# W's last quarter, the mask, the projection's order and ScalarE's sums moved in a two-layer graph kernel

## The chip, the cores and the metric

One core of a Trainium2 chip. The metric is the device time of one execution in microseconds; of several executions the median is given. The engines are TensorE (PE), VectorE (DVE), ScalarE (ACT), GpSimd (POOL) and SyncE (SP, here only a DMA queue); ScalarE too issues DMAs, in the order of its own list of instructions.

## The reference

96 nodes with 1024 features each, 3168 edges, all in float32. A layer of graph-masked attention, a residual with layer norm, a graph attention layer (GAT), and a second residual with layer norm:

```python
q, k, v = x @ wq.T + bq, x @ wk.T + bk, x @ wv.T + bv
q2, k2, v2 = q @ wiq.T + biq, k @ wik.T + bik, v @ wiv.T + biv   # then split in 16 heads of 64
mask = full(-inf); mask[src, dst] = softplus(edge_type_weights)[edge_type - 1]   # last edge wins
attn = softmax(q2 @ k2.T / 8 + mask)
x = layernorm(x + (attn @ v2) @ wo.T + bo)
h = x @ W
e = exp(-leaky_relu((h @ a_l)[src] + (h @ a_r)[dst], 0.1))
x = layernorm(x + elu(segment_sum(e * h[dst], src) / (segment_sum(e, src) + 1e-5)))
```

The eight weights of 1024 x 1024 (4 MB each, seven of the attention layer and W of the GAT layer) are nearly all of the 34 MB that are read.

## The kernel before

**The stream.** The seven weights of the attention layer are read as 28 tiles of 256 rows (1 MB), four to a weight, in the order wq, wk, wiq, wik, wv, wiv, wo: tiles 16 to 19 are wv's, 20 to 23 wiv's, 24 to 27 wo's. Each tile has four bands of 32 partitions. SyncE issues bands 0 and 1, one tile after another; ScalarE issues bands 2 and 3 at fixed places of its list (`LOADS_AT`, and written out by hand from tile 25 on). A tile goes into one of six `raw` buffers, so its load waits until the tile six before it is transposed. VectorE transposes each tile in two halves (L635) from `raw` to `wt`; TensorE then takes it: `column_products` (L908) up to tile 19, `row_products` (L922) with v for tiles 20 to 23, `project` (L1013) for tiles 24 to 27. W is loaded in four quarters by column into `gat_w_sb`, each behind a tile of the list `GAT_W_AFTER` on both queues.

**VectorE's list.** A `for` over the tiles transposes each one, and other work stands behind certain tiles: the mask's building from the counted edges (`read_count`, `build_mask`, L672 to L685) behind tile 17, `mask_scores` (L692, L697) behind tiles 17, 18, 20 and 21, `scale_probs` behind 21, 22 and 23, `evacuate_oT` (L745, it waits for `mix_heads` of TensorE) behind 24 and 26. Then follow `products_with_a((6, 7))` (L728; one product of W's columns with a, and its sum, for two of W's eight row blocks), `residual_1`, the statistics of the first layer norm (L704 to L708), and the rest of the GAT layer.

**GpSimd's list** from tile 17 on: when all quarters of W are there, 14 products of W's row blocks with one half of a (L445), in three buffers in turn, then `wsum`, the sum of W's row blocks (L447, L449), and then the power for the first layer norm (L457). The fourth product and every later one waits until ScalarE has summed the product three before it.

**ScalarE's list** evacuates TensorE's results (`evacuate`, L494; it waits for the tile's products), issues its bands, does the softmax's exponentials of one bank of four heads (`exps`, L503) and sums the products of GpSimd (`add_up`, L512). Behind tile 19 the order is written out by hand, with `evacuate_probsT` (L529) and `evacuate_v2` (L535), which waits for the second or fourth tile of wiv's products.

**TensorE's list** behind the tiles 20 to 23: transposes of the probabilities, `mix_heads(0)` and `mix_heads(1)` (attention times v2), and `project(t, g, js)`, which multiplies wo's tile t by half g of the mixed heads. Half 1 waits for the second `evacuate_oT`. Before, all of half 0 is done first, then all of half 1. Behind it stand the GAT layer's products with W, the transposes of y (L1092), the logits and the aggregation.

Of the kernel before, what the change touches and what calls it, by code (L numbers as in the profile page):

```python
# [30 lines left out]
def build(nc, x, src, dst, edge_type_5, etw, wq, bq, wk, bk, wv, bv, wiq, biq, wik, bik, wiv, biv, wo, bo,  # L31
# [23 lines left out]
    POOL_TURNS = 14  # L55
# [5 lines left out]
    TPM = F // TR  # L61
# [3 lines left out]
    T_WQ, T_WK, T_WIQ, T_WIK, T_WV, T_WIV, T_WO = [TPM * m for m in range(7)]  # L65
    BANDED_OUT = (T_WQ, T_WK, T_WV, T_WO)

    GAT_W_AFTER = (14, 15, 16, 17)

    BANK_ORDER = (0, 2, 1, 3)  # L70

# [6 lines left out]
    EDGES_AT = 12  # L78
# [18 lines left out]
    with ctx:  # L97
# [362 lines left out]
        def _(act):  # L460
# [77 lines left out]
            for tile in range(T_WIV):  # L538
                evacuate(tile, tile)
                if tile == 2:  # L540
                    act.wait_ge(edge_psum, 1)
                    nc.scalar.activation(edge_cols[:, :, :], misc[3][0:EP, 0:4 * EC].rearrange(
                        "p (k c) -> p k c", k=4), ACT.Copy).then_inc(edge_cols_ready, 1)
                if tile == GAT_A_AT:
                    act.wait_ge(gat_a_psum, 1)
                    nc.scalar.activation(gat_a_cols[:, :], wide[1][:, 0:NA], ACT.Copy).then_inc(gat_a_cols_ready, 1)
                for unit in LOADS_AT.get(tile, ()):
                    load(act, unit, ODD_BANDS)
                if tile == 3:
                    act.wait_ge(edge_cols_ready, 1)  # L550
                    act.wait_ge(pool_const, 1)
                for g in DST_GROUPS.get(tile, ()):
                    place_dst(g)
                if tile == 10:

                    act.wait_ge(etw_pre, 1)
                    link(nc.scalar.activation(etw_a[:, :], etw_a[:, :], ACT.Exp))
                    nc.scalar.activation(etw_a[:, :], etw_a[:, :], ACT.Ln, bias=1.0).then_inc(etw_ln, 1)
                if tile in (16, 17):
                    add_up((tile - 16,))  # L560
                if tile == 18:
                    exps(0)
                    add_up((2,))
            exps(2)
            load(act, T_WO + 1, ODD_BANDS)
            add_up((3,))
            exps(1)
            add_up((4,))
            exps(3)
            load(act, T_WO + 2, ODD_BANDS)  # L570
            add_up((5,))
            evacuate_probsT((0, 2))
            evacuate_v2(0)
            load(act, T_WO + 3, ODD_BANDS)
            add_up((6, 7, 8))
            evacuate_probsT((1, 3))
            add_up((9,))
            evacuate_v2(1)
            add_up(range(10, POOL_TURNS))
            act.wait_ge(mean_psum, 1)  # L580
            nc.scalar.activation(mean_rows[:, :], misc[1][:, 0:N], ACT.Copy).then_inc(mean_rows_ready, 1)
            act.wait_ge(rstd_ready, 1)
# [26 lines left out]
        def _(dve):  # L609
# [150 lines left out]
            for tile in range(1, TILES):  # L760
                transpose_tile(tile)
                if tile == ETW_AT:
                    dve.wait_ge(etw_in, 16)
                    nc.vector.scalar_tensor_tensor(out=etw_a[:, :], in0=etw_all[:, :], scalar=-1.0,
                                                   in1=etw_all[:, :], op0=ALU.mult, op1=ALU.min
                                                   ).then_inc(etw_pre, 1)
                    dve.wait_ge(xT_ready, 2)
                if tile in SPREAD_AT:
                    side = SPREAD_AT.index(tile)
                    dve.wait_ge(gat_a_cols_ready, 1)  # L770
                    nc.vector.transpose(gat_a_all[:, side, :].rearrange("p (m r) -> p m r", r=32),
                                        gat_a_cols[:, side * NA // 2:(side + 1) * NA // 2].rearrange(
                                            "p (m r) -> p m r", r=1).to_broadcast([P, NA // 2, 32])
                                        ).then_inc(gat_a_spread, 1)
                if tile == 6:
                    dve.wait_ge(edge_cols_ready, 1)
                    dve.wait_ge(pool_const, 1)
                for g in KEYS_AT.get(tile, ()):
                    compare_keys(g)
                if tile == EDGES_AT + 1:  # L780
                    soften_weights()
                if tile == EDGES_AT + 2:
                    read_edges()
                if tile == EDGES_AT + 5:
                    read_count()
                    build_mask()
                if tile == MASK_AT[0]:
                    dve.wait_ge(mask_ready, 1)
                if tile in MASK_AT:
                    mask_scores(BANK_ORDER[MASK_AT.index(tile)])  # L790
                for b in SCALES_AT.get(tile, ()):
                    scale_probs(b)
                if tile == 24:
                    evacuate_oT(0)
                if tile == 26:
                    evacuate_oT(1)
            products_with_a((6, 7))
            residual_1(0)
# [66 lines left out]
        def _(pe):  # L865
# [173 lines left out]
            pe.wait_ge(probsT_ready, 4)  # L1039
            project(0, 0, (0, 1))  # L1040
            mix_heads(1)
            for t in range(1, TPM):
                project(t, 0, (0, 1))
            pe.wait_ge(oT_ready, 2)
            for t in range(TPM):
                project(t, 1, (0, 1))

            def graph_products(part, ks):
# [97 lines left out]
```

## Time and profile before

| | us |
|---|---|
| median of 3 runs | 145.68 (144.73 to 146.08) |
| profiled execution | 144.87 |
| its span | 143.1 |
| TensorE busy | 126.6 (88%) |
| VectorE busy | 106.3 (74%) |
| GpSimd busy | 77.0 (54%) |
| ScalarE busy | 53.2 (37%) |

The span is that of the instructions; the 1.8 us beside it are the start and the end of the execution. Busy shares are means over stages: to about 100 us the DMA engines move some 350 GB/s, and behind about 108 us nearly nothing. TensorE's granted clock was full but for one stretch behind 80 us.

### The profile page before, as it was taken

How to read it: one execution, taken by the hardware profiler on the slowest of the kernel's cores; microseconds unless marked ns; L12 is line 12 of the kernel's file. 1: busy time of each engine (PE TensorE's matmuls, PEld its weight loads, DVE VectorE, ACT ScalarE, POOL GpSimd, SP SyncE). 2: the span in 40 equal slices, each digit the busy share in tenths (PEclk: the TensorE clock that was granted, in tenths of full speed). 3: DMA queues.
4: the chain of work that ended last, by engine and by line, in shares of the span. 5: the costliest groups of instructions: out<-in, count | busy, mean ns of one | idle time of the engine just before them, and what ended most of it. 6: DMA issues, size and time to landing. Idle time of an engine off the chain costs nothing.

```text
span 143.1 us, 3920 instructions
## 1 busy us (share of the span) xinstructions
PE 126.6 (88%) x1598; PEld 113.5 (79%) x1598; DVE 106.3 (74%) x207; ACT 53.2 (37%) x158; POOL 77.0 (54%) x76
## 2 busy tenths in 40 slices
PE   5959989899999799999996599999988999999920
PEld 5848979698899799999995599777677998877810
DVE  0456558579999999954189999999789965755462
ACT  3201211437774311211113317994985400163210
POOL 6997499999300076000009990797599998100010
PEclk9999999999999999999999789999999999999997
DMA  3999999999999999999999999999940000000003
GB/s 113 249 303 335 339 299 347 335 343 348 350 348 351 349 347 352 346 352 347 347 351 347 349 350 275 304 344 347 298 107 10 5 0 5 0 0 0 0 0 110
DMA packets 36298, 34.71 MB, mean 243 GB/s; under 512 B 3104, under 2 KB 36072, under 8 KB 36280
## 3 DMA queue, kind: packets, MB, share of 16 engines
q1 hardware_dynamic: 18134, 17.54, 40.6%
q10 hardware_dynamic: 17602, 16.82, 38.6%
q8 instruction: 12, 0.20, 0.6%
q0 software_dynamic: 544, 0.12, 0.5%
q14 instruction: 6, 0.05, 0.1%
HBM read 34.06 MB, written 0.39 MB: 241 GB/s over the span
## 4 chain that ended last, share of the span: by engine, by line
DMA 30%; PE 23%; DVE 19%; issue 18%; SPq 3%; ACTq 2%; ACT 1%; POOLq 0%; POOL 0%; DVEq 0%
DVE wt L635 11%; DMA raw<-in_L_gnn_wv 10%; DMA raw<-in_L_gnn_wk 9%; PE acc L908 9%; PE wide L922 7%; DMA raw<-in_L_gnn_wo 6%; DMA raw<-in_L_gnn_wq 5%; PE misc L1013 5%; DVE scratch L646 4%; SPq L326 2%; ACTq L318 2%; SPq L307 1%; PE acc L1052 1%; DVE wide L674 1%; DVE small L704 1%
## 5 line engine op out<-in xcount | busy, mean ns | idle before, releaser
L635 DVE STREAM_TRANSPOSE wt<-raw 128x1024 f32<-128x1024 f32 x56 | 66.7, 1224 | 17.8 <-DMA raw<-in_L_gnn_wv 7.1
L908 PE MATMUL acc<-xT,wt 128*64 128x96 f32 (+1 forms) x576 | 42.3, 266 | 6.4 <-DVE wt L635 6.3
L908 PEld LDWEIGHTS acc<-xT,wt 128*64 128x64 f32 (+1 forms) x576 | 39.8, 162 | 9.4 <-issue 5.1
L445 POOL TENSOR_TENSOR wa_prod<-gat_w_sb,gat_a_all 128x1024 f32<-128x1024 f32 x10 | 21.7, 2185 | 22.7 <-DMA gat_w_sb<-in_L_gnn_W 19.4
L922 PE MATMUL wide<-wt,vT 128*96 128x256 f32 x64 | 14.4, 380 | 0.0
L908 PE MATMUL acc<-qT,wt 128*64 128x96 f32 (+1 forms) x192 | 13.2, 258 | 0.8 <-ACT q2T L494 0.8
L908 PEld LDWEIGHTS acc<-qT,wt 128*64 128x64 f32 (+1 forms) x192 | 12.6, 155 | 1.2 <-ACT q2T L494 0.9
L908 PE MATMUL acc<-kT,wt 128*64 128x96 f32 (+1 forms) x192 | 13.1, 257 | 0.0
L908 PEld LDWEIGHTS acc<-kT,wt 128*64 128x64 f32 (+1 forms) x192 | 12.7, 155 | 0.2
L512 ACT ACTIVATE wa_prod<-wa_prod 128x1024 f32<-128x1024 f32 x10 | 10.5, 1054 | 6.2 <-POOL wa_prod L445 6.2
L922 PEld LDWEIGHTS wide<-wt,vT 128*96 128x96 f32 x64 | 10.2, 163 | 3.2
L1013 PE MATMUL misc<-qT,wt 128*64 128x96 f32 x256 | 11.2, 247 | 1.1 <-issue 0.7
L1013 PEld LDWEIGHTS misc<-qT,wt 128*64 128x64 f32 x256 | 10.7, 137 | 1.6 <-issue 0.8
L445 POOL TENSOR_TENSOR scratch<-gat_w_sb,gat_a_all 128x1024 f32<-128x1024 f32 x4 | 8.7, 2187 | 3.8 <-ACT scratch L512 3.7
L518 ACT ACTIVATE apart<-node_ids,edge_cols 128x96 f32<-128x96 f32 x25 | 7.2, 363 | 8.8 <-issue 5.7
L457 POOL TENSOR_TENSOR small<-small 96x1 f32<-96x1 f32 x2 | 1.1, 568 | 16.8 <-DVE small L708 16.8
L432 POOL TENSOR_SCALAR edge_work<-edge_work 128x25 f32<-128x25 f32 x1 | 0.3, 295 | 13.8 <-DVE scratch L646 13.8
L646 DVE SCALAR_TENSOR_TENSOR scratch<-misc,edge_cols,later 128x128 f32<-128x128 f32 x25 | 7.1, 342 | 0.0
L449 POOL TENSOR_TENSOR wsum<-wsum,gat_w_sb 128x384 f32<-128x384 f32 x6 | 6.4, 1074 | 0.5
L429 POOL TENSOR_SCALAR probs<-probs 128x2400 bf16<-128x2400 bf16 x1 | 6.3, 6298 | 0.1
L503 ACT ACTIVATE probs<-probs,small 96x96 f32<-96x96 f32 x16 | 5.8, 361 | 1.5 <-issue 1.5
L494 ACT ACTIVATE k2T<-acc,biasT 128x96 f32<-128x96 f32 x8 | 2.3, 335 | 10.2 <-PE acc L908 10.2
(171 smaller groups left out, 171.1 us busy)
## 6 DMA issues: line engine op xcount, KB each, us to landing
raw<-in_L_gnn_wq SPq DMA_DIRECT2D x17, 128.0 KB, 7.3
raw<-in_L_gnn_wiq SPq DMA_DIRECT2D x8, 256.0 KB, 11.2
raw<-in_L_gnn_wiq ACTq DMA_DIRECT2D x8, 256.0 KB, 11.5
raw<-in_L_gnn_wik SPq DMA_DIRECT2D x8, 256.0 KB, 10.9
raw<-in_L_gnn_wik ACTq DMA_DIRECT2D x8, 256.0 KB, 11.5
gat_w_sb<-in_L_gnn_W ACTq DMA_DIRECT2D x8, 256.0 KB, 12.0
gat_w_sb<-in_L_gnn_W SPq DMA_DIRECT2D x8, 256.0 KB, 12.4
raw<-in_L_gnn_wv ACTq DMA_DIRECT2D x8, 256.0 KB, 12.0
```

Of the source, the lines that this page charges most:

```text
L318: queue.dma_start(to[:, j], rows[j, :, :, 256 * a:256 * a + 256]).then_inc(first_in[tile][j], 16)
L429: nc.gpsimd.tensor_scalar(src_hot, src_hot, 0.0, None, ALU.is_equal).then_inc(src_hot_ready, 1)
L445: nc.gpsimd.tensor_tensor(products[turn % 3], w_cols[:, k, :], gat_a_all[:, side, :], ALU.mult).then_inc(wa_prod_ready, 1)
L449: ins = nc.gpsimd.tensor_tensor(wsum[:, :], wsum[:, :], w_cols[:, k, 0:3 * P], ALU.add)
L503: nc.scalar.activation(probs[:, hh, :], probs[:, hh, :], ACT.Exp, bias=col(NMAX + 4 * b + slot_of(hh)), accum_out=col(ROWSUM + 4 * b + slo ...
L512: nc.scalar.activation(products[turn % 3], products[turn % 3], ACT.Copy, accum_out=wa[:, k, side:side + 1]).then_inc(wa_ready, 1)
L518: last = nc.scalar.activation(apart[:, j, :], node_ids[:, :], ACT.Square, scale=-1.0, bias=edge_cols[:, 1, DG * g + j:DG * g + j + 1])
L635: nc.vector.transpose(o, i).then_inc(wt_ready, 1)
L646: last = nc.vector.scalar_tensor_tensor(out=junk[0:EP, at + j * EP:at + (j + 1) * EP], in0=misc[g % 4][0:EP, j * EP:(j + 1) * EP], scalar= ...
L908: last = nc.tensor.matmul(acc[turn % 2][c:c + cols, j * N:(j + 1) * N], wt[:, slot, at:at + cols], rhs[:, k, :], start=(k == 0), stop=(k = ...
L922: last = nc.tensor.matmul(wide[t // 2][0:N, (t % 2) * TR:(t % 2 + 1) * TR], vT[:, k, :], wt[:, slot, k * TR:(k + 1) * TR], start=(i == 0), ...
L1013: last = nc.tensor.matmul(misc[2 + t // 2][c:c + PROJECT_COLS, i * N:(i + 1) * N], wt[:, tile % NWT, at:at + PROJECT_COLS], oT[:, k, :], s ...
```

## The change

W's last quarter goes behind tile 18 instead of 17 on both queues. VectorE builds the mask behind tile 16 instead of 17, and evacuates the second half of the mixed heads behind tile 25 instead of 26. TensorE projects tile by tile: half 0 and half 1 of a tile follow each other. ScalarE's first sum stands behind tile 18 instead of 16; the other sums, the exponentials, the evacuations and the loads of tiles 26 and 27 stand in another order.

```diff
-    GAT_W_AFTER = (14, 15, 16, 17)
+    GAT_W_AFTER = (14, 15, 16, 18)
...
-                if tile in (16, 17):
-                    add_up((tile - 16,))
                 if tile == 18:
                     exps(0)
-                    add_up((2,))
+                    add_up((0,))
             exps(2)
+            add_up((1,))
             load(act, T_WO + 1, ODD_BANDS)
+            exps(1)
+            add_up((2,))
+            evacuate_v2(0)
+            load(act, T_WO + 2, ODD_BANDS)
+            exps(3)
             add_up((3,))
-            exps(1)
+            load(act, T_WO + 3, ODD_BANDS)
             add_up((4,))
-            exps(3)
-            load(act, T_WO + 2, ODD_BANDS)
-            add_up((5,))
             evacuate_probsT((0, 2))
-            evacuate_v2(0)
-            load(act, T_WO + 3, ODD_BANDS)
-            add_up((6, 7, 8))
+            add_up((5, 6))
+            evacuate_v2(1)
             evacuate_probsT((1, 3))
-            add_up((9,))
-            evacuate_v2(1)
-            add_up(range(10, POOL_TURNS))
+            add_up(range(7, POOL_TURNS))
...
-                if tile == EDGES_AT + 5:
+                if tile == EDGES_AT + 4:
                     read_count()
                     build_mask()
...
-                if tile == 26:
+                if tile == 25:
                     evacuate_oT(1)
...
             project(0, 0, (0, 1))
             mix_heads(1)
-            for t in range(1, TPM):
+            project(1, 0, (0, 1))
+            pe.wait_ge(oT_ready, 2)
+            project(0, 1, (0, 1))
+            project(1, 1, (0, 1))
+            for t in (2, 3):
                 project(t, 0, (0, 1))
-            pe.wait_ge(oT_ready, 2)
-            for t in range(TPM):
                 project(t, 1, (0, 1))
```

## Rows read from the trace of the kernel before

**Rows 1.** VectorE in order of time: start, duration (us), line, operation, count, idle before

```profile
72.24 2.37 DVE L635 STREAM_TRANSPOSE wt<-raw 128x1024 f32<-128x1024 f32 x2 [3.66 <-DMA raw<-in_L_gnn_wv]
74.54 0.21 DVE L684 TENSOR_SCALAR absentT<-wide 96x96 f32<-96x96 f32 x1
...
77.68 0.75 DVE L692 SCALAR_TENSOR_TENSOR probs<-misc,mask 96x96 f32<-96x96 f32 x4
...
78.94 2.36 DVE L635 STREAM_TRANSPOSE wt<-raw 128x1024 f32<-128x1024 f32 x2
...
82.43 4.61 DVE L635 STREAM_TRANSPOSE wt<-raw 128x1024 f32<-128x1024 f32 x4
```

**Rows 2.** SyncE's DMA issues; then issue to landing of tiles 18, 19, 20 (last column)

```profile
61.21 2.74 SPq L326 DMA_DIRECT2D gat_w_sb<-in_L_gnn_W  x2
63.99 5.61 SPq L307 DMA_DIRECT2D raw<-in_L_gnn_wv  x4
...
raw<-in_L_gnn_wv SPq DMA_DIRECT2D x1, 256.0 KB, 12.8
...
raw<-in_L_gnn_wv SPq DMA_DIRECT2D x1, 256.0 KB, 12.9
...
raw<-in_L_gnn_wiv SPq DMA_DIRECT2D x2, 128.0 KB, 10.5
```

**Rows 3.** TensorE in order of time: tiles 17, 18 and 19, 20 to 22, probabilities, mix_heads

```profile
73.63 3.81 PE L908 MATMUL acc<-xT,wt 128*128 128x96 f32 x32
80.31 8.21 PE L908 MATMUL acc<-xT,wt 128*64 128x96 f32 x96 [2.87 <-DVE wt L635]
88.36 10.53 PE L922 MATMUL wide<-wt,vT 128*96 128x256 f32 x48
98.72 0.83 PE L1025 MATMUL misc<-ident,probs 96*96 96x96 f32 x8
...
106.77 0.87 PE L996 MATMUL acc<-late 96*32 96x96 f32 x32
```

**Rows 4.** Busy time by engine, 80 to 85 us; then granted clock, DMA share, GB/s

```profile
80.00:85.00 5.00, 4.69 (x66) 4.60 (x67) 4.97 (x10) 0.65 (x3) 5.00 (x3) 0.66 1.11 349
```

**Rows 5.** TensorE's last projections; and tile 27's load in the chain of waits

```profile
110.91 6.82 PE L1013 MATMUL misc<-qT,wt 128*64 128x96 f32 x160 [0.47 <-DVE wt L635]
...
99.94 8.51 DMA raw<-in_L_gnn_wo
```

**Rows 6.** VectorE from tile 27 on: transposition, products with a, residual_1, statistics

```profile
108.48 2.37 DVE L635 STREAM_TRANSPOSE wt<-raw 128x1024 f32<-128x1024 f32 x2
110.77 2.99 DVE L728 SCALAR_TENSOR_TENSOR raw<-gat_w_sb,gat_a_all 128x1024 f32<-128x1024 f32 x1
...
115.50 0.98 DVE L755 SCALAR_TENSOR_TENSOR vT<-misc,biasT,xT 128x96 f32<-128x96 f32 x4
...
120.53 1.29 DVE L704 BATCH_NORM_STATS2 small<-wide 96x6 f32<-96x512 f32 x2 [1.68 <-PE wide L1092]
```

**Rows 7.** GpSimd in order of time: products 1, 2; 7, 8; 10, 11; wsum; power

```profile
75.32 3.95 POOL L445 TENSOR_TENSOR wa_prod<-gat_w_sb,gat_a_all 128x1024 f32<-128x1024 f32 x2 [19.44 <-DMA gat_w_sb<-in_L_gnn_W]
...
92.48 4.85 POOL L445 TENSOR_TENSOR wa_prod<-gat_w_sb,gat_a_all 128x1024 f32<-128x1024 f32 x2 [0.92 <-ACT wa_prod L512]
...
101.71 4.33 POOL L445 TENSOR_TENSOR wa_prod<-gat_w_sb,gat_a_all 128x1024 f32<-128x1024 f32 x2 [2.28 <-ACT wa_prod L512]
...
114.57 6.84 POOL L449 TENSOR_TENSOR wsum<-wsum,gat_w_sb 128x384 f32<-128x384 f32 x6
122.33 0.59 POOL L457 TENSOR_TENSOR small<-small 96x1 f32<-96x1 f32 x1 [0.92 <-DVE small L708]
```

**Rows 8.** The page's groups of ScalarE's sums and exponentials: busy us, mean ns of one

```profile
L512 ACT ACTIVATE wa_prod<-wa_prod 128x1024 f32<-128x1024 f32 x10 | 10.5, 1054 | 6.2 <-POOL wa_prod L445 6.2
...
L503 ACT ACTIVATE probs<-probs,small 96x96 f32<-96x96 f32 x16 | 5.8, 361 | 1.5 <-issue 1.5
```

**Rows 9.** ScalarE in order of time: evacuation of v2's second half

```profile
106.13 0.58 ACT L535 ACTIVATE late<-wide 96x512 f32<-96x512 f32 x1
```

## Prediction

> **What bounds the kernel now.** I read the page's slices first, then the chain of waits, then each engine's list in order of time from 72 us on, because all that the change touches lies there. Up to about 82 us the DMA stream sets the time: tile after tile VectorE waits for its data. The reader is to see who is late from then on, and on whom.
>
> Tile 17 begins the moment it has landed, after 3.66 us of idle VectorE [rows 1]. Behind it stand the mask (74.6 to 77.7) and the first four score sums, so tile 18 begins at 78.94 [rows 1]. It had landed at 65.40+12.8 = 78.2 [rows 2], so the mask costs only 0.7 us there. TensorE ended tile 17 at 77.44 and waited 2.87 us for tile 18 [rows 3]; then its clock stood at the lower level, 1.2 GHz, for 3.4 us (a mean of 0.66 over 5 us) [rows 4], which cost it about 1.7 us. From tile 19 on VectorE has a backlog and no longer waits for data. TensorE runs on it: the products of tiles 20 to 22 start at 88.36 and end at 98.72 [rows 3]. The projection of wo ends at 110.91+6.82 = 117.7, and its last 160 matmuls stand behind the transposition of tile 27 [rows 5], whose last band ScalarE asked for only at 99.94. Behind that, VectorE's products with a and residual_1 [rows 6], TensorE's transposes, the statistics at 120.53 and GpSimd's power at 122.33 follow [rows 6, 7]. GpSimd had ended wsum at 114.57+6.84 = 121.41, only 0.92 us before the power was asked for [rows 7]. That short slack is the number on which the forecast rests.
>
> **Part 1: W's last quarter behind tile 18.** On SyncE's queue it moves past two DMAs of tile 18, on ScalarE's past two more, 0.5 MB each; no bytes are added. Tile 18 takes its place in the line. SyncE issued the quarter at 61.21 and 62.6, tile 18 at 63.99 and 65.40 [rows 2]. In the old place of the quarter tile 18 should land about 2.8 us earlier, at 75.4, and the quarter lands at 78.2. What is ahead of tile 19 doesn't change, so it lands as before at 68.23+12.9 = 81.1, and tile 20 at 73.5+10.5 = 84.0 [rows 2]. ScalarE issues nothing of W between 59.5 and 63.1 now; its line of transfers (12 us deep) can't run dry in that time, so I cost this at nothing. If it did, about 1 us of the stream would be lost.
>
> **Part 2: mask behind tile 16.** VectorE's read_count and build_mask (10 instructions, 74.6 to 77.68, 3.1 us) go into the 3.66 us for which VectorE waited for tile 17 [rows 1]: 68.6+3.1 = 71.7, and tile 17 lands at 72.2. Cost nothing, with 0.5 us of cover; what it reads, the transposed count, is older than that. Behind tile 17 only the score sums are left (1.26 us, 77.68 to 78.94), so tile 18 begins at 74.6+1.3 = 75.9 instead of 78.94 and ends at 78.2.
>
> **Parts 1 and 2 together.** TensorE does tile 18 without a pause, 77.44 to 80.4. Then it waits for the first half of tile 19, to 81.1+1.2 = 82.3: a pause of 1.9 us where there was one of 2.87. A pause of that length stands nowhere else in the dense part of this trace. The nearest rows on both sides are the pause of 2.87 us, behind which the clock fell [rows 3, 4], and the one of 0.47 us at 110.91, behind which it didn't [rows 5]. The price lies between nothing and 1.7 us; I take nothing, since no pause but the longest of the kernel's middle was followed by a fall, and keep the other end as a rival. Tile 19 takes 3.8 us as tile 17 did [rows 3], and ends at 86.1 (88.36 before). VectorE does tile 20 at 84.0 instead of 84.7 (tiles 19 and 20 from 82.43 in 4.61) [rows 1]. So of 3.0 us won at tile 18 only 0.7 are left, since tiles 19 and 20 come off the DMA stream at the same time as before. Tile 20 is ready at 86.3, tile 21 (behind 1.2 us of score sums) at 89.8, tile 22 (behind 1.9 us) at 94.1; tiles 23 and 24 follow 0.7 earlier than before. TensorE, at 3.45 us a tile (88.36 to 98.72 is three) [rows 3], ends tile 21 at 93.25 and tile 22 at 94.1+3.45 = 97.55, against 98.72: 1.2 us won.
>
> **Part 3: the projection.** From tile 22's end to mix_heads(1) it was 8.05 us (98.72 to 106.77) [rows 3]; the new order of ScalarE there (evacuate_v2(1) ahead of the second pair of probsT) costs about as much. So mix_heads(1) runs 105.6 to 106.4. VectorE has done tile 25 by 103.7 and now waits for it 2.7 us before it may begin tile 26; tile 27's transposition ends at 106.9+4.6 = 111.5, 0.8 us later than the 110.77 of before [rows 6]. The earlier load of tile 27 (asked for at about 95.5, not 99.94 [rows 5]) therefore gains nothing. TensorE has seven pieces of 32 matmuls left, 1.36 us each (160 in 6.82) [rows 5], about 9.7 us: 116.2, against 117.7. But products_with_a stands behind tile 27: 111.5+4.7 = 116.2 (110.77 to 115.50) [rows 6], residual_1 then takes 2×0.9 [rows 6] to 118.1, and y's transposes end at 120.0, the statistics' start being 0.5 us earlier than the 120.53 of before.
>
> **Part 4: GpSimd and ScalarE's sums.** GpSimd starts when W's last quarter is there: 78.3 instead of 75.32 [rows 7]. Three buffers let it make three products, to 84.6. The fourth waits for ScalarE's first sum, which now stands behind exps(0), and that behind tile 18's products and four DMA issues: about 85.6. The fifth waits for add_up((1,)), behind evacuate(19) at 86.1, two issues and exps(2) (4×0.36 [rows 8]): 89.6. The sixth runs 92.2 to 94.2. The seventh waits for add_up((3,)), and this is the tight one. It stands behind evacuate_v2(0), which ScalarE can't do before TensorE has ended tile 21: 93.3+0.55 for v2 [rows 9]+1.45 for exps(3)+1.1 for the sum [rows 8] = 96.4. Also queued behind that wait are exps(3), wanted by VectorE only at 97, and both loads of wo, not wanted before 104 and 109: these have cover. Before, the seventh product began at 92.48 and wsum ended at 121.41, with 2.28 us of waiting in it [rows 7]: 26.65 us of work. (VectorE's products with a fall into this stretch before and after.) New end: 96.4+26.65 = 123.1. It can't be less than that unless a product is faster than 2.2 us; the fastest rows (3.95 for two [rows 7]) would save 8×0.2 = 1.6 us.
>
> The 26.65 us hold a delay that the trace shows on VectorE's side: the first of its products with a took 2.99 us and both 4.73 [rows 6], while GpSimd worked, against 1.2 us for a transposition of as many elements (2.37 for two) [rows 1]. The Trainium skill (SBUF — State Buffer, section "SBUF: two separate sides") states that a VectorE instruction with two inputs in SBUF and a GpSimd one take a shared pair of ports for a whole instruction, while the other is blocked. By that rule GpSimd loses about 1.1 us twice here (an estimate: 4.73 less two times 1.2, halved), in whatever part of its list the two products fall; if they fell behind its last instruction, it would end 2.2 us earlier, at 120.9. They begin at 111.5 and so fall in as before.
>
> **The sum.** VectorE asks for the power at about 121.8 (0.5 earlier); GpSimd is free at 123.1, so the power starts 123.1-122.33 = 0.8 us later than before, and all behind it (logits, attention, the last products) moves by as much. Profiled execution: 144.87+0.8 = 145.7 us. The profiled execution of before lies 0.8 under the median of the three runs, 145.68. I forecast a median, so the 0.8 of the change is added to that: **146.5 us**, and so with the rivals' times. A measurement of this kernel can tell about 1%, 1.5 us, from no change.
>
> **Rivals.** *GpSimd keeps pace.* With products at 2.0 us it ends at 121.5, and VectorE's list decides: -0.5 us, 145.2. For it speaks that the fastest products are like that; against it that those of the same stretch took 2.4 [rows 7]. *The stream comes earlier (faster).* If tiles 19 and 20 land 2 us sooner than I read from the issues, VectorE begins tile 19 at 79.5, everything behind moves by 3 us, the seventh product begins at about 94 and the power at about 120.5: -2.0 us, 143.7. Against it: no bytes are removed ahead of tile 19. *The clock falls in the new pause (slower).* It decides at 80.4 to 82.3: then tile 19's products (3.8 us) take 1.7 us more, as at tile 18 of before, tile 21 ends at 94.7 instead of 93.25, v2's evacuation and the seventh product move by 1.4, and GpSimd ends at 124.5: +2.2 us, 147.9. For it speaks that the new pause is still two thirds of the one behind which the clock fell; against it that the clock stood all through the shorter ones. The Trainium skill (TensorE: Matmul & The Clock Gate, section "What's actually happening") says that the monitor isn't started with the kernel, so one pause may drop the clock in one execution and not in the next; the trace, one execution, shows one drop. *The change doesn't do what it says:* tile 18 lands at 78.2 as before because ScalarE's half is asked for no earlier. Since tile 19 sets what follows, the sum stays: +0.8.
>
> **How the numbers follow.** Forecast 0.45, with a spread of 0.8 each way from the pace of GpSimd's products; GpSimd keeps pace 0.2; the stream earlier 0.13; the clock falls 0.17; others 0.05. Faster by over 1% is the earlier stream and a little of the second case: 0.16. Slower by over 1% is the clock case and the upper end of the forecast: 0.25. Within 1%: 0.59. The range reaches from -1.4 to +2.2: 144.3 to 147.9.
>
> **What would show it.** Right: no mask work between tile 17 and tile 18; tile 18's transposition at 76 and tile 19's at 81; TensorE's pause behind tile 18 about 1.9 us at full clock; VectorE idle nearly 3 us in front of evacuate_oT(1); the power on GpSimd released by GpSimd's own wsum and not by VectorE. Wrong: wsum ended before 121.5, tile 19 begun before 80, tile 27's transposition ended before 110.5, or a granted clock of 0.5 behind 82.

## The result, and the profile after

Against runs of the kernel before on the same chip the change makes the kernel **slower by 2.5%: 149.5 us to 145.88, ratio 1.0245 (95% interval 1.016 to 1.033)**. Measured again, among the experiments below, it is 148.3 to 145.5, ratio 1.019 (1.014 to 1.024). The forecast was 146.5 us, in a range to 147.9. Medians are of all executions, ratios of the fast ones alone, since some executions of either kernel fall in a slower state. The profiled execution of after took 148.81 us (span 147.0; 143.1 before); the one of the second measurement 147.62 (span 145.9).

In the first profile of after VectorE begins the tiles 14 to 17 between 1.0 and 1.2 us later than in the profile of before, though nothing ahead of tile 16 is changed; in the second one 0.3 us later (tile 16 at 66.51, 66.21 before). So the two traces of the changed kernel differ by a shift of the DMA stream, and I read stages mostly as distances.

VectorE, after, first profile (columns as in [rows 1]):

```profile
72.52 0.25 DVE L673 TENSOR_TENSOR mask<-mask,wide 96x96 f32<-96x96 f32 x1
73.41 2.37 DVE L633 STREAM_TRANSPOSE wt<-raw 128x1024 f32<-128x1024 f32 x2 [0.65 <-DMA raw<-in_L_gnn_wv]
...
76.92 2.36 DVE L633 STREAM_TRANSPOSE wt<-raw 128x1024 f32<-128x1024 f32 x2
...
82.56 2.37 DVE L633 STREAM_TRANSPOSE wt<-raw 128x1024 f32<-128x1024 f32 x2 [2.06 <-DMA raw<-in_L_gnn_wv]
...
108.71 0.56 DVE L743 TENSOR_TENSOR qT<-acc,biasT 128x384 f32<-128x384 f32 x1 [2.89 <-PE acc L994]
109.18 4.61 DVE L633 STREAM_TRANSPOSE wt<-raw 128x1024 f32<-128x1024 f32 x4
113.72 2.48 DVE L726 SCALAR_TENSOR_TENSOR raw<-gat_w_sb,gat_a_all 128x1024 f32<-128x1024 f32 x1
...
116.25 3.26 DVE L726 SCALAR_TENSOR_TENSOR raw<-gat_w_sb,gat_a_all 128x1024 f32<-128x1024 f32 x1
```

The mask is done before tile 17 lands; tile 18 begins 2 us earlier than in [rows 1] although this stream is 1.2 us late; tile 19 waits for its data. VectorE waits 2.89 us in front of evacuate_oT(1). The products with a, 4.73 us in [rows 6], take 5.7, and they begin 3 us later (113.72, 110.77 before).

TensorE, after: tile 19, its pause in front of it, and the products with W (answering to [rows 3, 4]); the second fence is the row by window:

```profile
83.95 5.41 PE L906 MATMUL acc<-xT,wt 128*128 128x96 f32 x32 [2.55 <-DVE wt L633]
89.20 10.53 PE L920 MATMUL wide<-wt,vT 128*96 128x256 f32 x48
...
120.78 1.94 PE L1052 MATMUL acc<-gat_w_sb,vT 128*96 128x256 f32 x8 [2.75 <-DVE vT L753]
```

```profile
85.00:90.00 5.00, 5.00 (x29) 4.84 (x29) 4.50 (x8) 2.28 (x8) 3.18 (x2) 0.66 1.11 345
```

The pause is there, the clock falls behind it to its lower level for 3.4 us, and tile 19's products take 5.41 us instead of 3.8. There is a second pause, of 2.75 us, that before had not.

GpSimd, after (answering to [rows 7]):

```profile
79.53 3.96 POOL L445 TENSOR_TENSOR wa_prod<-gat_w_sb,gat_a_all 128x1024 f32<-128x1024 f32 x2 [23.59 <-DMA gat_w_sb<-in_L_gnn_W]
...
86.78 2.36 POOL L445 TENSOR_TENSOR wa_prod<-gat_w_sb,gat_a_all 128x1024 f32<-128x1024 f32 x1 [0.96 <-ACT wa_prod L512]
92.94 2.00 POOL L445 TENSOR_TENSOR wa_prod<-gat_w_sb,gat_a_all 128x1024 f32<-128x1024 f32 x1 [3.80 <-ACT wa_prod L512]
...
99.85 4.71 POOL L445 TENSOR_TENSOR wa_prod<-gat_w_sb,gat_a_all 128x1024 f32<-128x1024 f32 x2 [2.44 <-ACT wa_prod L512]
...
113.11 5.31 POOL L445 TENSOR_TENSOR wa_prod<-gat_w_sb,gat_a_all 128x1024 f32<-128x1024 f32 x2
...
120.31 5.98 POOL L449 TENSOR_TENSOR wsum<-wsum,gat_w_sb 128x384 f32<-128x384 f32 x6
126.25 0.59 POOL L457 TENSOR_TENSOR small<-small 96x1 f32<-96x1 f32 x1
```

The power begins without idle time right behind wsum: no releaser stands in its row, where [rows 7] had 0.92 us of waiting for VectorE. The chain of waits says the same: from ScalarE's sum at 98.73 on it runs through GpSimd alone, for 28 us:

```profile
98.73 1.05 ACT wa_prod L512 x2
99.78 0.07 issue
99.85 4.71 POOL wa_prod L445 x2
104.56 1.96 POOL scratch L445
106.51 4.31 POOL wa_prod L445 x2
...
125.29 1.00 POOL wsum L449
126.29 0.55 POOL small L457
```

### The profile page after: what moved, and what is told of

The parts are those of the page before. It is cut to its first block, busy times and chain, and to the rows that moved or that the text cites. A ratio compares the mean times of both kernels' runs of the same rounds, so it can differ in the third digit from the quotient of the medians.

```text
span 147.0 us, 3920 instructions
## 1 busy us (share of the span) xinstructions
PE 128.3 (87%) x1598; PEld 115.3 (78%) x1598; DVE 107.5 (73%) x207; ACT 53.8 (37%) x158; POOL 76.8 (52%) x76
## 4 chain that ended last, share of the span: by engine, by line
DMA 30%; POOL 18%; PE 16%; issue 15%; DVE 15%; ACT 2%; SPq 1%; ACTq 0%; POOLq 0%; DVEq 0%
DMA raw<-in_L_gnn_wv 18%; POOL wa_prod L445 10%; DVE wt L633 9%; DMA raw<-in_L_gnn_wk 9%; PE acc L906 9%; PE wide L920 5%; DVE scratch L644 4%; POOL wsum L449 4%; POOL scratch L445 3%; DMA x_nodes<-in_x 3%; SPq L307 1%; POOL wsum L447 1%; PE misc L875 1%; PE misc L870 1%; ACT probs L503 1%
## 5 line engine op out<-in xcount | busy, mean ns | idle before, releaser
L445 POOL TENSOR_TENSOR wa_prod<-gat_w_sb,gat_a_all 128x1024 f32<-128x1024 f32 x10 | 22.7, 2287 | 30.8 <-DMA gat_w_sb<-in_L_gnn_W 23.6
L1052 PE MATMUL acc<-gat_w_sb,vT 128*96 128x256 f32 (+1 forms) x32 | 5.8, 329 | 2.8 <-DVE vT L753 2.8
L1052 PEld LDWEIGHTS acc<-gat_w_sb,vT 128*96 128x96 f32 x32 | 4.3, 163 | 3.7 <-issue 2.9
L494 ACT ACTIVATE vT<-acc,biasT 128x96 f32<-128x96 f32 x8 | 2.3, 337 | 11.8 <-PE acc L906 8.3
```

The source lines that it names most:

```text
L445: nc.gpsimd.tensor_tensor(products[turn % 3], w_cols[:, k, :], gat_a_all[:, side, :], ALU.mult).then_inc(wa_prod_ready, 1)
L494: last = nc.scalar.activation(to[:, chunk, :], acc[turn % 2][:, j * N:(j + 1) * N], ACT.Identity, bias=biasT[:, KC * brow + chunk:KC * bro ...
L1052: last = nc.tensor.matmul(acc[part][0:N, 0:cols.stop - cols.start], yT[:, k, :], gat_w_sb[:, k, cols], start=(k == 0), stop=(k == KC - 1))
```

## The experiments

Theory 1: the clock's fall behind the new pause is most of the loss. Theory 2: ScalarE's new list is the loss, since it delays its sums, and with them GpSimd's products and the end of GpSimd's list. Times are medians; every ratio is to the kernel before on the same chip. The mean granted clock of an execution (1 is full) is given where it bears on a theory.

**1. The pause filled (fill).** Changed kernel plus, behind tile 18's products:

```diff
+                if tile == 18:
+                    for _ in range(8):
+                        nc.tensor.matmul(wide[0][:, 3 * P:4 * P], ident[:, :], ident[:, :], start=True, stop=True)
```

> The changed kernel with 8 matmuls of the identity (128x128, into a part of a bank that is written over later) on TensorE behind tile 18's products, in the pause in front of tile 19. In the changed kernel's trace TensorE stood still there for 2.55 us, its clock fell, and tile 19's products took 5.41 us instead of 3.8. Theory 1 (the fallen clock is most of the loss): the clock stays full, tile 19's products end 1.6 us earlier, the seventh product and the power on GpSimd too; 149.5 becomes 147.7 to 148.1. Theory 2 (GpSimd's later start and its waits on ScalarE are the loss, whatever the clock does): within 0.4 us of 149.5.

Measured: 149.37 us (146.86 to 150.0), ratio 1.027 (1.020 to 1.034). In its profiled execution the clock held and tile 19 took 3.78 us; that one is the run at 146.86. The other three, which have no profile, were at 148.9 to 150.0. Their mean granted clock was 0.980 to 0.987, above the 0.960 to 0.976 of the changed kernel's first four executions, and the median is the same. That speaks against Theory 1, but four executions that lie 3 us apart don't settle it: the profiled one fits Theory 1 as well as these three contradict it. Runs 5, 6 and 11 settle it.

**2. W's quarter back behind tile 17 (w17).**

```diff
-    GAT_W_AFTER = (14, 15, 16, 18)
+    GAT_W_AFTER = (14, 15, 16, 17)
```

> The changed kernel with W's last quarter back behind tile 17; the mask, the projection and ScalarE's list stay as changed. GpSimd starts its products about 3 us earlier, tile 18 lands 3 us later. Theory 1 (clock): tile 18 is late again, TensorE pauses in front of it and the clock falls there as before the change, tile 19 follows without a pause; GpSimd's seventh product still waits for tile 21 by way of v2's evacuation: about 148.5. Theory 2 (GpSimd's late start): the time falls to about 146.5, as GpSimd's end is 3 us earlier.

Measured: 148.66, ratio 1.020 (1.016 to 1.025). GpSimd did start 2.8 us earlier, and then stood still in front of its fourth product for 7.21 us, until 90.23. That is 3.5 us later than in after (86.78), since ScalarE's first sum stands behind tile 18's products, and those come later here:

```profile
76.76 3.95 POOL L445 TENSOR_TENSOR wa_prod<-gat_w_sb,gat_a_all 128x1024 f32<-128x1024 f32 x2 [20.57 <-DMA gat_w_sb<-in_L_gnn_W]
80.67 2.36 POOL L445 TENSOR_TENSOR scratch<-gat_w_sb,gat_a_all 128x1024 f32<-128x1024 f32 x1
90.23 2.37 POOL L445 TENSOR_TENSOR wa_prod<-gat_w_sb,gat_a_all 128x1024 f32<-128x1024 f32 x1 [7.21 <-ACT wa_prod L512]
...
99.79 4.70 POOL L445 TENSOR_TENSOR wa_prod<-gat_w_sb,gat_a_all 128x1024 f32<-128x1024 f32 x2 [2.17 <-ACT wa_prod L512]
```

The wait is made good by the seventh product: it is at 99.79, as in after (99.85). Where W stands is not what sets it; ScalarE's list is.

**3. The old projection (oldp).** In the changed kernel:

```diff
-                if tile == 25:
+                if tile == 26:
                     evacuate_oT(1)
...
-            project(1, 0, (0, 1))
-            pe.wait_ge(oT_ready, 2)
-            project(0, 1, (0, 1))
-            project(1, 1, (0, 1))
-            for t in (2, 3):
+            for t in range(1, TPM):
                 project(t, 0, (0, 1))
+            pe.wait_ge(oT_ready, 2)
+            for t in range(TPM):
                 project(t, 1, (0, 1))
```

> The changed kernel with TensorE's projection in the old order and evacuate_oT(1) behind tile 26 again. VectorE no longer waits 2.9 us in front of tile 26. My forecast had this wait cost 0.8 us at tile 27 and nothing at the end, as GpSimd ends last: 149.2 to 149.6. Rival: VectorE's products with a, which come 3 us earlier in its list then, collide with GpSimd's products one step earlier and free both: 148.0 or less.

Measured: 148.65, ratio 1.021 (1.014 to 1.027), not told apart from the changed kernel. VectorE's products with a began at 110.7, 3 us earlier, and took 5.8 us; then VectorE waited 1.25 us for ScalarE's last sum. What is won on one list is lost in front of the other.

**4. One sum ahead of v2 (sumv2).**

```diff
             add_up((2,))
+            add_up((3,))
             evacuate_v2(0)
             load(act, T_WO + 2, ODD_BANDS)
             exps(3)
-            add_up((3,))
```

> The changed kernel with one step of ScalarE's list moved: add_up((3,)) stands in front of evacuate_v2(0) and not behind it and exps(3). GpSimd's seventh product, which began at 99.85 in the changed kernel, can begin at about 97.4, when the sixth is done. Theory 2 (GpSimd's list is the end's bound and its seventh product hangs on v2's evacuation): GpSimd ends 2.4 us earlier, VectorE's list decides, 0.9 us faster, 148.6. Theory 1 alone (the clock delays TensorE and all that follows): no more than 0.3 us.

Measured: 147.08, ratio 1.011 (1.007 to 1.015): about half of the loss is gone with one line. More than the 0.9 us that I gave it: the last product, VectorE's products with a and TensorE's pause (1.63 us, 2.75 in after) all came earlier too. In its profile the clock held behind the first pause, but that is not where the gain comes from: among its executions the shortest, 146.31 us, had a mean granted clock of 0.976, and those of 147.21 and 147.89 us had 0.997 and 0.996. The seventh product begins without waiting:

```profile
95.77 2.38 POOL L445 TENSOR_TENSOR wa_prod<-gat_w_sb,gat_a_all 128x1024 f32<-128x1024 f32 x1
98.82 2.37 POOL L445 TENSOR_TENSOR wa_prod<-gat_w_sb,gat_a_all 128x1024 f32<-128x1024 f32 x1 [0.68 <-ACT wa_prod L512]
```

**5. ScalarE's list alone (actonly).** The kernel before with ScalarE's new list and nothing else of the change:

```diff
-                if tile in (16, 17):
-                    add_up((tile - 16,))
                 if tile == 18:
                     exps(0)
-                    add_up((2,))
+                    add_up((0,))
             exps(2)
+            add_up((1,))
             load(act, T_WO + 1, ODD_BANDS)
-            add_up((3,))
             exps(1)
-            add_up((4,))
+            add_up((2,))
+            evacuate_v2(0)
+            load(act, T_WO + 2, ODD_BANDS)
             exps(3)
-            load(act, T_WO + 2, ODD_BANDS)
-            add_up((5,))
+            add_up((3,))
...
```

> The kernel before with ScalarE's new list as the only change: first sum behind tile 18, evacuate_v2(0) in front of exps(3) and the fourth sum, the loads of tiles 26 and 27 earlier. W's quarter, the mask and the projection stay as before. Theory 2 (ScalarE's list sets GpSimd's end, wherever W and the mask stand): GpSimd stands still some 7 us in front of its fourth product, its seventh product still begins behind v2's evacuation, and the time is 2 to 2.5% over the kernel before, 148.5 to 149.3. Theory 1 (the clock, or the place of W): within 1% of the kernel before.

Measured: 149.12, ratio **1.024** (1.020 to 1.029): the whole loss. GpSimd waited 7.9 us in front of its fourth product, and the seventh began at 100.54 (stream 1.5 us late in this execution):

```profile
91.07 2.37 POOL L445 TENSOR_TENSOR wa_prod<-gat_w_sb,gat_a_all 128x1024 f32<-128x1024 f32 x1 [7.90 <-ACT wa_prod L512]
...
100.54 4.70 POOL L445 TENSOR_TENSOR wa_prod<-gat_w_sb,gat_a_all 128x1024 f32<-128x1024 f32 x2 [2.08 <-ACT wa_prod L512]
```

The end of the kernel was not reached by the road that Theory 2 names, though. The power waited for VectorE, not for GpSimd's wsum, as TensorE had waited for ScalarE's last sum:

```profile
121.50 2.49 PE L1050 MATMUL acc<-gat_w_sb,vT 128*96 128x256 f32 x8 [2.30 <-ACT wa_prod L512]
...
127.53 0.59 POOL L457 TENSOR_TENSOR small<-small 96x1 f32<-96x1 f32 x1 [0.60 <-DVE small L706]
```

Behind that pause the clock fell too, for 3.4 us, and y's transposes took 1.91 us instead of 1.04. So part of this run's loss comes by way of the clock; it is the late sums that make the pause.

**6. Without ScalarE's list (noact).** The kernel before with the mask behind tile 16 and the projection tile by tile (the lines of run 3, the other way round):

```diff
-                if tile == EDGES_AT + 5:
+                if tile == EDGES_AT + 4:
                     read_count()
                     build_mask()
...
-                if tile == 26:
+                if tile == 25:
                     evacuate_oT(1)
```

> The kernel before with two parts of the change: the mask behind tile 16, and the projection tile by tile with evacuate_oT(1) behind tile 25. ScalarE's list and W's quarter stay as before. Theory 2: GpSimd's end stays near 121.4, and the time is within 1% of the kernel before (-0.5 to +1 us, as VectorE's wait in front of tile 26 costs up to 0.8). Rival (VectorE's wait of nearly 3 us in front of tile 26 is part of the loss): 1 to 2 us slower.

Measured: 144.72, ratio **0.995** (0.993 to 0.997). VectorE waits in front of evacuate_oT(1) here too, and it costs nothing:

```profile
107.99 0.56 DVE L745 TENSOR_TENSOR qT<-acc,biasT 128x384 f32<-128x384 f32 x1 [2.73 <-PE acc L996]
...
122.10 0.59 POOL L457 TENSOR_TENSOR small<-small 96x1 f32<-96x1 f32 x1
```

The power begins right behind wsum here as well (wsum ended at 115.18+6.84 = 122.02), but 3 to 4 us earlier than in the two profiles of the changed kernel.

Runs 5 and 6 together show the cause: ScalarE's new list is the loss, and the rest of the change costs nothing. By which road the late sums reach the end differs: through GpSimd's list up to the power (after, again, run 3), or through the last product, whose sum TensorE waits for (run 5).

**7. Moved sum and filled pause (sumv2fill).** Both edits of runs 1 and 4.

> The changed kernel with add_up((3,)) in front of evacuate_v2(0), and with the 8 matmuls in TensorE's pause behind tile 18 as well. If the clock's fall in that pause costs time in most executions, this is 1 to 1.5 us faster than the kernel with the moved sum alone (ratio to the kernel before 1.000 to 1.004, against 1.011). If the clock counts for nothing once GpSimd's seventh product no longer hangs on tile 21: ratio 1.008 to 1.014.

Measured: 147.0, ratio 1.009 (1.006 to 1.013), against 1.011: no difference that this can tell.

**8. Mask and filled pause in the kernel before (bmaskfill)**, with the 8 matmuls behind tile 17.

> The kernel before with the mask behind tile 16 and 8 matmuls of the identity on TensorE behind tile 17, in its pause in front of tile 18. The clock should hold, and tile 18's and 19's products end at 86.5 instead of 88.4. Theory: VectorE's list from tile 20 on and GpSimd's late end leave 0.3 to 1 us of it, ratio 0.993 to 0.998. Rival (the pause and the clock set the end of the kernel before): 1.5 to 2 us faster, ratio 0.987 to 0.990.

Measured: 144.97, ratio 0.9965 (0.994 to 0.999).

**9. The mask alone (bmask).** The kernel before with the first two changed lines of run 6.

> The kernel before with the mask behind tile 16 as its only change. Tile 18 begins 0.7 us earlier, when it lands, and tile 19 as before or little earlier: ratio 0.994 to 0.999. Against the run with the mask and the projection together (0.995) it tells what the projection does: if the projection costs or gains nothing, the two are equal within 0.002.

Measured: 145.22, ratio 0.997 (0.993 to 1.001). In its profile the clock fell behind 80 us, in that of run 8 it held, and the two ratios are the same: VectorE's list, not TensorE, leads from tile 20 on.

**10. wsum early (wsum).** The changed kernel with GpSimd's seven additions moved from behind the products into a function sum_w, called ahead of the fourth:

```diff
             for turn, (k, side) in enumerate(POOL_SIDES):
+                if turn == 3:
+                    sum_w()
                 if turn >= 3:
                     pool.wait_ge(wa_ready, turn - 2)
```

> The changed kernel with GpSimd's seven additions for wsum (6.6 us of work) between its third and fourth product, where and behind which it stands still 4.8 us anyway, instead of behind the fourteenth. If the power waits for GpSimd's own list (the changed kernel's trace), it now starts when VectorE asks for it, 0.9 us earlier: 148.6, ratio 1.018. If the late products themselves, by way of VectorE's blocked products with a and TensorE's pause, are all of the loss: still 1.0245.

Measured: 148.57, ratio 1.017 (1.009 to 1.025): as the first theory there said, but with a wide interval. GpSimd then waits 8.3 us for VectorE ahead of the power, and the time is still high: VectorE's products with a take 5.7 us beside the late last products, as in after, and TensorE pauses. In this profile the clock fell behind that second pause:

```profile
120.52 2.43 PE L1055 MATMUL acc<-gat_w_sb,vT 128*96 128x256 f32 x8 [2.75 <-DVE vT L756]
122.74 1.91 PE L1095 MATMUL wide<-ident,vT 128*96 128x128 f32 x8
```

The transposes of y took 1.91 us, where they take 1.04 at the full clock. It is one execution, and the longest of the five.

**11. Both pauses filled (twofills).** Run 1's matmuls, and behind the last projection:

```diff
+            for _ in range(10):
+                nc.tensor.matmul(acc[1][:, 3 * P:4 * P], ident[:, :], ident[:, :], start=True, stop=True)
```

> The changed kernel with 8 matmuls of the identity in the pause behind tile 18, as in the run with them alone, and 10 more in TensorE's second pause, between the last projection and the products with W (2.75 us in the changed kernel). The run with the first eight alone had no fall of the clock in its profile and 146.86 us, but a median of 149.37. If the executions at 149 to 150 are those in which the clock falls behind the second pause (as in the profile of the kernel with ScalarE's list alone, where it fell near 122 us), the ratio goes from 1.027 to 1.010 to 1.014. If not: it stays at 1.024 or more.

Measured: 148.28 (148.19 to 148.60), ratio 1.018 (1.012 to 1.024). Between the two expectations. The spread shrank from 3 us to 0.4, so falls of the clock may well be behind the spread of the changed kernel (147.6 to 150.2 in its second measurement). But most of the loss stays with the clock full: the mean granted clock was 0.992 to 0.996 in all five executions. The added matmuls themselves held nothing up in the profile, where TensorE still waited 0.41 and 0.73 us for VectorE behind them. This is what takes Theory 1 away as the main cause. In its profile ScalarE was also stuck for 1.29 us in front of exps(3), behind the DMA issues of tile 26 that the change puts there.

**12. The late first sums alone (latesums).** In the kernel before:

```diff
-                if tile in (16, 17):
-                    add_up((tile - 16,))
                 if tile == 18:
                     exps(0)
-                    add_up((2,))
+                    add_up((0, 1, 2))
```

> The kernel before with one step changed: ScalarE's first two sums stand behind tile 18's exponentials with the third, not behind tiles 16 and 17. GpSimd stands still about 8 us in front of its fourth product and its seventh begins near 96 instead of 92.5, of which the 2.3 us that it waits later in the kernel before take up a part. Theory A (the late first sums are the other part of the loss): ratio 1.006 to 1.012. Theory B (only v2's place in front of the fourth sum costs): 0.998 to 1.003.

Measured: 147.44, ratio 1.010 (1.005 to 1.016). But not by the road that I had expected. GpSimd caught up: wsum ended at 124.4, and its row for the power has 1.09 us of waiting for VectorE. Two things made TensorE late. The clock stood low behind the first pause for 6.8 us, where it was 3.4 us in before, and tiles 18 and 19 took 9.32 us instead of 8.21. The three sums in a row pushed back evacuate(19), for which TensorE then waited:

```profile
81.45 9.32 PE L906 MATMUL acc<-xT,wt 128*64 128x96 f32 x96 [2.90 <-DVE wt L633]
...
93.87 8.01 PE L920 MATMUL wide<-wt,vT 128*96 128x256 f32 x36 [0.50 <-ACT vT L494]
```

The five executions say the same: the two with a mean granted clock of 0.979 and 0.981 took 146.21 and 146.33 us (about 1.005 of the 145.5 of before), the three with 0.962 to 0.973 took 147.4 to 148.0. So about half of this run's 1% goes with the clock, and Theory A's range was met in part by luck.

**13. v2's evacuation early, alone (v2early).** The kernel before with evacuate_v2(0) and tile 26's load ahead of exps(3), and tile 27's load behind it; sums four and five stay ahead:

```diff
             add_up((4,))
+            evacuate_v2(0)
+            load(act, T_WO + 2, ODD_BANDS)
             exps(3)
-            load(act, T_WO + 2, ODD_BANDS)
+            load(act, T_WO + 3, ODD_BANDS)
             add_up((5,))
             evacuate_probsT((0, 2))
-            evacuate_v2(0)
-            load(act, T_WO + 3, ODD_BANDS)
```

> The kernel before with one step changed: evacuate_v2(0) and tile 26's load in front of exps(3), the rest of the sums where they were (the fourth and fifth sum ahead of it). The sixth sum comes 1 us later, and GpSimd's later wait of 2.3 us takes that up. Theory A: 0.998 to 1.004. Theory B: 1.006 or more.

Measured: 145.04, ratio 0.996 (0.993 to 0.999). Harmless. So an early evacuation of v2 costs where the sum for which GpSimd waits is behind it, as run 4 shows from the other side, and nothing where that sum stands ahead of it.

**14. The changed kernel again (again).**

> The changed kernel once more, unchanged. Ratio 1.020 to 1.028, and its profile shows the power right behind GpSimd's wsum. Whether the clock falls behind the pause in front of tile 19 may differ from the first profile.

Measured: 148.27 (147.62 to 150.21), ratio 1.019 (1.014 to 1.024), just under what I had put down. The clock fell in the first pause (2.34 us) again.

**15. A version beyond the change (best).** Run 6 plus three steps: one of VectorE's products with a in its wait ahead of evacuate_oT(1), wsum between the eighth and ninth product, the 8 matmuls:

```diff
+                if turn == 8:
+                    sum_w()
...
                 if tile == 25:
+                    products_with_a((6,))
                     evacuate_oT(1)
-            products_with_a((6, 7))
+            products_with_a((7,), 1)
...
+                if tile == 17:
+                    for _ in range(8):
+                        nc.tensor.matmul(wide[0][:, 3 * P:4 * P], ident[:, :], ident[:, :], start=True, stop=True)
```

> The kernel before with the mask behind tile 16, the projection tile by tile, and not ScalarE's new list nor W's new place; and, beyond the change: one of VectorE's two products with a in front of evacuate_oT(1), where VectorE stood still 2.9 us; GpSimd's wsum between its eighth and ninth product, where it stood still 3.5 us; 8 matmuls on TensorE behind tile 17. The statistics come 0.8 to 1.5 us earlier and the power is not held up by wsum: ratio 0.985 to 0.990, against 0.995 without the additions. If the end is not set by these lists: 0.993 to 0.997.

Measured: 147.48, ratio 1.010 (1.004 to 1.017), a miss. The delayed ninth product is the one whose sum stands in ScalarE's list ahead of evacuate_probsT((1, 3)); TensorE waited 2.52 us in front of the projection.

**16. wsum one product later (best2).**

```diff
-                if turn == 8:
+                if turn == 9:
                     sum_w()
```

> The kernel before with the mask behind tile 16 and the projection tile by tile, ScalarE's list and W's place as before, and three additions: one of VectorE's two products with a in front of evacuate_oT(1), GpSimd's wsum between its ninth and tenth product (it waits 3.5 us there), 8 matmuls on TensorE behind tile 17. Nothing that feeds TensorE is moved this time. VectorE's tail is 1 to 1.8 us shorter, the power isn't held up by wsum: ratio 0.986 to 0.992. If TensorE's projection ends last whatever VectorE does: 0.993 to 0.996.

Measured: 148.6, ratio 1.023 (1.019 to 1.027). The same trap one step on: the tenth sum stands ahead of evacuate_v2(1).

```profile
109.52 1.48 PE L1003 MATMUL acc<-late 96*32 96x96 f32 x32 [2.89 <-ACT late L538]
```

**17. That evacuation ahead of the sum (mended).** Run 16 and:

```diff
             evacuate_probsT((1, 3))
-            add_up((9,))
             evacuate_v2(1)
-            add_up(range(10, POOL_TURNS))
+            add_up(range(9, POOL_TURNS))
```

> The kernel of best2 (mask behind tile 16, projection tile by tile, one of VectorE's products with a in front of evacuate_oT(1), GpSimd's wsum between its ninth and tenth product, 8 matmuls behind tile 17), with evacuate_v2(1) in front of the tenth sum in ScalarE's list, not behind it. In best2 TensorE's mix_heads(1) waited 2.89 us for that evacuation. If this wait was the whole of best2's loss: ratio 0.986 to 0.994. If the moved wsum and the moved product cost in another way: over 1.0.

Measured: 148.14, ratio 1.015 (1.009 to 1.021). No longer held up there, TensorE now waits for the last sum itself:

```profile
119.66 1.94 PE L1060 MATMUL acc<-gat_w_sb,vT 128*96 128x256 f32 x8 [2.57 <-ACT wa_prod L515]
```

In these three runs wsum ahead of products made a product late whose sum somebody waited for; behind all products, as in run 6, the power starts right behind it. From its seventh product on GpSimd's list has no place for wsum that costs nothing, of those tried.

**18. The harmless steps together (three).** The edits of runs 6 and 13, and nothing else.

> The kernel before with the three steps that cost nothing alone: the mask behind tile 16 and the projection tile by tile (0.995 together), and v2's evacuation with tile 26's load in front of exps(3) (0.996 alone). If their gains are of different waits they add up: 0.990 to 0.993. If GpSimd's wsum, right behind which the power starts in the run of the first two, is the limit of both: 0.994 to 0.998.

Measured: 144.56, ratio **0.994** (0.990 to 0.997), the fastest of all kernels run, a little ahead of run 6 (0.995), which lies within its interval.

## Why the prediction was wrong

Compared with the second profile of after (again), in which the stream is only 0.3 us off, so that the forecast's clock times can be read against it:

- *Parts 1 and 2* held. Mask hidden; tile 18 at 76.02 (75.9); tile 19 at 81.43 (81.1); tile 20 at 84.33 (84.0).
- *The price of the new pause ("I take nothing")*: **this step failed.** The pause was 2.34 us (1.9), the clock fell, and tile 19's products ended at 88.2 (86.1). It was the rival of the falling clock; its +2.2 us is near what this execution shows. But the fall is not what the measured loss rests on, as run 11 shows (1.018 with the clock full), and run 7 (no gain from a filled pause).
- *Part 3*: VectorE's wait ahead of evacuate_oT(1) was 2.9 us (2.7), and by runs 3 and 6 it costs nothing, as said. **What failed is "111.5+4.7 = 116.2".** The products with a began 1.1 us later, at 112.6 (mix_heads(1) was at 106.64, not 105.6), and took 5.7 us, not 4.7. Now both fall beside GpSimd's last products, where before the second fell beside its short additions. VectorE was done with them at 118.3 (116.2), TensorE paused 2.73 us, and VectorE asked for the power at about 124.2, not 121.8. So the forecast's 0.5 us gained there was a loss of 2.
- *Part 4*: the road was right, its size was not. The first product was at 78.59 (78.3), and from the seventh product to wsum's end it was 26.4 us (26.65). **The mis-sized term is the start of the seventh product: 98.71 us, not 96.4.** Of these 2.3 us, 1.8 are the end of tile 21's products (95.0, not 93.25: clock and late stream), and 0.5 the way from there through v2, exps(3) and the sum (3.7 us, not 3.1), where the DMA issues of tile 26 that the change puts ahead of exps(3) hold ScalarE 0.28 us. I had called them covered.
- *The sum* (second profile): power at 125.08 against 122.33 before, 2.75 us later, and the span 2.8 us longer; forecast 0.8. That GpSimd's list would decide was right for this execution: the power has no releaser in its row. But VectorE asked only 0.9 us earlier, and where wsum was out of the way (run 10) the loss was still 1.7%. The medians, 149.5 and 148.3 us, are 3.0 and 1.8 us over the forecast of 146.5.
- *What I weighed wrong*: the tail has two lists that end close together, GpSimd's and VectorE's, and both are tied to the same late products. I summed them as if only the later one moved.

What stays open: what the unprofiled executions at 149 us and over of runs 1 and 14 do. Falls of the clock in the second pause fit the changed kernel (they are in the profiles of runs 5 and 10, run 11's spread is narrow, and in the first measurement the changed kernel's 148.81, 149.17 and 149.82 us have mean clocks of 0.976, 0.971 and 0.966), but this was not seen in those executions. They fit run 1 less well: 146.86 and 148.89 us were taken at the same mean clock, 0.986 and 0.987. How the loss divides among the steps of ScalarE's list is open too: the 1.0% of run 12 and the 0.8 to 1.35% that run 4 won back come near run 5's 2.4% together, but half of run 12's went with the clock.

## What to carry to other kernels

When work is moved in one engine's list, write down for every waiting instruction what stands behind it and who needs that: one line (a sum ahead of an evacuation instead of behind it) was worth half of this loss, and an "improvement" of mine failed three times (runs 15 to 17) by putting a product late on whose sum an evacuation or TensorE waited further on. Slack of 0.9 us on an engine that is busy half of the time on average is no slack: read the end of its list, not its share. A pause of an engine that you create has its own price if a clock may fall in it; take the worse level into the range where the traces show a fall behind a pause of like length.

## What the runs showed of the hardware

- TensorE's clock fell to the lower level behind first pauses of 2.17 to 2.90 us in the profiles of before, after (twice), w17, oldp, actonly, bmask, latesums, v2early and wsum, and not behind pauses of 2.52 (sumv2), 2.16 (noact) and 1.83 us (three). Of the second pauses, those of 2.30 (actonly) and 2.75 us (wsum) were followed by a fall, and those of 2.75 and 2.73 (after, twice), 2.72 (w17), 2.50 (oldp) and 2.57 us (mended) were not. Like lengths, either outcome. One fall cost 1.6 us at tile 19 (5.41 to 3.78). The Trainium skill (TensorE: Matmul & The Clock Gate, section "What's actually happening") says that the monitor runs freely and doesn't start with the kernel; that pauses of one length end either way is what one would see then. In every profile the clock also stood low in the last microseconds (in before from 141 us on), which the mean granted clocks given above contain.
- VectorE's product with two inputs in SBUF took 1.18 us where it began just ahead of GpSimd's product (run 15: 105.29 and 105.34) and 3.26 us where it began beside one under way (after), one and the same instruction. GpSimd's pair of products that it met took 5.32 and 5.31 us instead of 4.32. This agrees with the rule of shared ports that the Trainium skill (SBUF — State Buffer, section "SBUF: two separate sides") states: the one that starts first has the ports for its whole instruction. It was worth a full microsecond of the tail here, since the change shifted which of GpSimd's instructions stood beside it.
